# A four-layer vision kernel: layer 0's opening reordered, and layer 3's softmax sums made by ScalarE

**Profile.** One profiled execution on the slowest core, in us unless ns is written; L12 is line 12 of the kernel. 1 busy time (PEld: TensorE's weight loads), 2 busy tenths in 40 slices (PEclk: granted clock), 3 DMA queues, 4 the chain that ended last, 5 costly groups with the idle time before them and its releaser, 6 DMA issues. The chain is left out here.

```text
span 635.6 us, 15494 instructions; the slowest of 8 cores (632.2 to 635.6 us)
## 1 busy us (share of the span) xinstructions
PE 566.7 (89%) x5663; PEld 510.4 (80%) x5663; DVE 474.9 (75%) x663; ACT 357.4 (56%) x490; POOL 365.9 (58%) x225
## 2 busy tenths in 40 slices
PE   5868989899999999999999999978898686888876
PEld 4537989899999999999999999955786465566565
DVE  2876999998999999888888888766763575263644
ACT  4364665576776577557656765453664633463344
POOL 2119998799999999999999998310101312002010
PEclk9778999899999999999999999999998978999999
DMA  8200000000000000000000000056000000081000
GB/s 238 70 1 1 2 1 1 2 3 1 3 2 1 1 2 2 2 2 2 2 2 2 2 2 1 2 199 198 1 2 18 1 5 4 2 257 78 1 1 18
DMA packets 2521, 17.95 MB, mean 28 GB/s; under 512 B 784, under 2 KB 1168, under 8 KB 1936
## 3 DMA queue, kind: packets, MB, share of 16 engines
q1 hardware_dynamic: 2448, 16.97, 8.3%
HBM read 16.70 MB, written 0.26 MB: 27 GB/s over the span
## 5 line engine op out<-in xcount | busy, mean ns | idle before, releaser
L740 PE MATMUL l_banks<-l_vs,l_wgt_t 128*128 128x88 f32 x2304 | 348.5, 260 | 3.7 <-DVE l_picked L976 3.4
L740 PEld LDWEIGHTS l_banks<-l_vs,l_wgt_t 128*128 128x128 f32 x2304 | 346.5, 192 | 5.2 <-issue 5.1
L881 POOL TENSOR_TENSOR l_wgt<-l_hx,l_hy 128x1024 f32<-128x1024 f32 x144 | 307.7, 2154 | 26.2 <-PE l_banks L722 22.0
L722 PE MATMUL l_banks<-cst,l_wgt 128*128 128x128 f32 x1152 | 313.4, 274 | 2.9 <-POOL l_wgt L881 2.9
L821 ACT ACTIVATE l_wgt_t<-l_banks 128x1024 f32<-128x1024 f32 x144 | 147.6, 1025 | 125.1 <-PE l_banks L740 121.8
L722 PEld LDWEIGHTS l_banks<-cst,l_wgt 128*128 128x128 f32 x1152 | 203.9, 177 | 4.0 <-issue 4.0
L976 DVE TENSOR_TENSOR l_picked<-l_banks,l_pick 128x704 f32<-128x704 f32 x144 | 127.3, 884 | 35.6 <-PE l_banks L740 35.0
L982 DVE TENSOR_REDUCE l_core<-l_picked 128x8 f32<-128x792 f32 x128 | 123.5, 966 | 0.0
L948 DVE TENSOR_TENSOR l_hx<-l_om,cst 128x1152 f32<-128x1152 f32 x32 | 48.7, 1524 | 0.0
L803 ACT ACTIVATE l_hx<-l_hx 128x1152 f32<-128x1152 f32 x32 | 37.1, 1160 | 8.2 <-DVE l_hx L948 8.0
L808 ACT ACTIVATE l_hx<-l_hx 128x1152 f32<-128x1152 f32 x32 | 37.0, 1158 | 0.2
(11 more groups left out here) (400 smaller groups left out, 782.9 us busy)
## 6 DMA issues: line engine op xcount, KB each, us to landing
bands<-in_bands SPq DMA_DIRECT2D x1, 6144.0 KB, 22.0
conv<-in_conv SPq DMA_DIRECT2D x1, 4096.0 KB, 19.9
late<-in_late SPq DMA_DIRECT2D x1, 2496.0 KB, 15.1
conv<-in_conv SPq DMA_DIRECT2D x1, 1024.0 KB, 6.5
cst<-in_cst SPq DMA_DIRECT2D x1, 876.5 KB, 9.3
x<-in_x SPq DMA_DIRECT2D x2, 256.0 KB, 4.4
early<-in_early SPq DMA_DIRECT2D x1, 344.0 KB, 5.4
rows<-in_rows SPq DMA_DIRECT2D x1, 344.0 KB, 6.6
```

The source lines that it names most:

```text
L722: last = pe.transpose(flip[n % 2][:, p, :], wgt[:, n % 3, p].rearrange("t r x -> t (r x)"), const(cst, "ident"))
L740: last = pe.matmul(val[n % 2][:, p, 0:SC], wgt_t[:, n % 2, p, :], vs[:, g].rearrange("p c k -> p (c k)"), start=True, stop=True)
L881: pool.tensor_tensor(wgt[:, n % 3], hx[:, i % 2, u * UP:(u + 1) * UP, :].unsqueeze(2).broadcast_to([P, UP, STRIP, W]), hy[:, i % 2, u * UP ...
```

**Old kernel.**

| what | value |
| --- | --- |
| time, median of 3 | 635.86 us (635.57 to 636.48) |
| profiled execution's own time | 637.11 us |
| its span, slowest core | 635.6 us (cores: 632.2 to 635.6) |
| TensorE busy | 566.7 us (89%) |
| VectorE busy | 474.9 us (75%) |
| ScalarE busy | 357.4 us (56%) |
| GpSimd busy | 365.9 us (58%) |

**Computes.**

```python
# layer 0 (deformable convolution), x: (4, 128, 32, 32) f32, G = 16 groups, 9 points each
xn = ln(xh, ln1_g, ln1_b); xproj = xn @ inp_w + inp_b
x1 = gelu(ln(depthwise3x3(xn) + dw_b, dwln_g, dwln_b))
offset = x1 @ off_w + off_b
m = softmax((x1 @ mask_w + mask_b).reshape(B, H, W, G, 9), -1)
xh = xh + (sample_bilinear(xproj, offset) * m).sum(points) @ out_w + out_b
xh = xh + gelu(ln(xh) @ mlp_w1 + mlp_b1) @ mlp_w2 + mlp_b2
# layer 1: attention over all 1024 tokens; layer 2: window attention, 9x9 convolution, mlp
# layer 3: queries of every token; keys of 4x4 patches (heads 0-3) and of 8x8 patches (heads 4-7)
attn = softmax(q @ k.T * SCALE, -1); o = attn @ v
out = concat(o1, o2) @ wo + bo + x
out = out + gelu(ln(out) @ w1 + b1) @ w2 + b2
```

**Modification.** Layer 0: one more tap on TensorE; biases laid out by ScalarE from two small sums of GpSimd; part 0's largest value, subtraction and exponential ahead of the second half's norm; 16 points of the x hats (`opening`) made first; part 1's scaling and rounding on ScalarE. `norm_mlp`: the square-root table loaded ahead of the square, the second half's rounded input made by VectorE, and GpSimd's side work held until the first half's input is split. Layer 3: the exponential in five pieces, four of them accumulating their sums.

```diff
 # Located (layer 0)
-        return [scaled, bounded, raised, rounded, row_in_strip, largest, less, sums, inverse] + [shares] * part
+        if part:
+            return [largest, less, row_in_strip, sums, inverse, shares]
+        return [scaled, bounded, raised, rounded, row_in_strip, largest, less, sums, inverse]
+    def act_steps(self, act, part, om_read):
...
+        def scaled():
+            act.wait_ge(om_read, NT)
+            act.activation(k, py, ACT.Relu, scale=1.0 / STEP, bias=self.half).then_inc(self.k_scaled, 1)
+        def bounded():
+            act.activation(k, k, ACT.Relu, scale=-1.0, bias=self.top_strip).then_inc(self.k_bounded, 1)
+        def raised():
+            act.activation(k, k, ACT.Identity, scale=-1.0, bias=self.up).then_inc(self.k_raised, 1)
+        def rounded():
+            act.activation(k, k, ACT.Identity, bias=self.down).then_inc(self.k_rounded, 1)
...
 # conv_layer
-    first_pe = K0 * K0 - 3
+    first_pe = K0 * K0 - 4
...
-                convolve(1, pe_taps[:1])
+                convolve(1, pe_taps[:2])
                 norm2.spreads(pe, 0)
                 norm2.spreads(pe, 1)
-                convolve(1, pe_taps[1:])
+                convolve(1, pe_taps[2:])
...
 # conv_layer, ScalarE
+                def lay_out_biases():
+                    act.wait_ge(loads.early, 3 * 16)
+                    act.activation(om[:, :, 2 * GP:3 * GP], spread("L0_offmask_b", 2 * GP), ACT.Copy).then_inc(bias_ready, 1)
+                    act.wait_ge(base_ready, 2)
+                    act.activation(om[:, :, 0:GP], base[:, 0].unsqueeze(1).broadcast_to([P, NT, GP]), ACT.Copy).then_inc(bias_ready, 1)
+                    for t in range(NT):
+                        act.activation(om[:, t, GP:2 * GP], base[:, 1], ACT.Identity, bias=const(cst, "iota_x", t * TILE // W, 1)).then_inc(bias_ready, 1)
...
                 begin(1)
+                lay_out_biases()
...
-                others = {2 * HU - 2: lambda: located.exponentials(act, 1)}
+                others = {HU + 1: lambda: located.exponentials(act, 1)}
+                others.update(zip((0, 1, 7, 8), located.act_steps(act, 1, om_read)))
...
+                def opening():
+                    d = hx[:, 0, 0:OPENING]
+                    act.wait_ge(opening_dx, 1)
+                    act.activation(d, d, ACT.Abs).then_inc(opening_abs, 1)
+                    act.wait_ge(opening_abs, 1)
+                    act.activation(d, d, ACT.Relu, scale=-1.0, bias=1.0).then_inc(opening_hx, 1)
+                located.exponentials(act, 0)
                 hat_y(0)
+                opening()
+                for n in range(2, PARTS):
+                    norm2.finish(act, n)
                 for piece in range(PIECES):
-                    if piece == PIECES - 1:
-                        for n in range(2, PARTS):
-                            norm2.finish(act, n)
-                        located.exponentials(act, 0)
                     size_x(0, piece)
                     hat_x(0, piece)
 # conv_layer, GpSimd
-                pool.tensor_tensor(om[:, :, 0:GP], spread("L0_offmask_b", 0), ..., ALU.add).then_inc(bias_ready, 1)
-                pool.tensor_tensor(om[:, :, GP:2 * GP], spread("L0_offmask_b", GP), ..., ALU.add).then_inc(bias_ready, 1)
-                pool.tensor_copy(om[:, :, 2 * GP:3 * GP], spread("L0_offmask_b", 2 * GP)).then_inc(bias_ready, 1)
+                for k, grid in enumerate(("grid_x", "grid_y")):
+                    pool.tensor_tensor(base[:, k], row(rows, "L0_offmask_b", k * GP, GP), const(cst, grid, 0, GP), ALU.add).then_inc(base_ready, 1)
...
-                    pool.wait_ge(hx_ready, i * PIECES + ((u + 1) * UP - 1) // PP + 1)
+                    if (n + 1) * UP <= OPENING:
+                        pool.wait_ge(opening_hx, 1)
+                    else:
+                        pool.wait_ge(hx_ready, i * PIECES + ((u + 1) * UP - 1) // PP + 1)
 # conv_layer, VectorE
-                convolve(1, dve_taps[:4])
+                convolve(1, dve_taps)
                 norm2.inverse(dve, 0)
                 norm2.inverse(dve, 1)
-                convolve(1, dve_taps[4:])
+                dve.wait_ge(loads.early, 3 * 16)
+                dve.wait_ge(projected_ready, 1)
+                add_bias(0)
                 norm2.scale(dve, 0)
                 norm2.scale(dve, 1)
...
-                others = dict(zip((1, 3, 5, 7, 8, 10, 12, HU + 10, HU + 12, HU + 14), located.dve_steps(dve, 1)))
+                others = dict(zip((4, HU - 1, HU + 4, HU + 8, 2 * HU + 3, 2 * HU + 5), located.dve_steps(dve, 1)))
...
                 begin = located.dve_steps(dve, 0)
-                for step in begin[:5]:
+                for step in begin[:-2]:
                     step()
+                for n in range(2, PARTS):
+                    norm2.inverse(dve, n)
+                opening()
+                for n in range(2, PARTS):
+                    norm2.scale(dve, n)
                 for piece in range(PIECES):
                     distance_x(0, piece)
-                for n in range(2, PARTS):
-                    norm2.inverse(dve, n)
-                for step in begin[5:-2]:
-                    step()
-                for n in range(2, PARTS):
-                    norm2.scale(dve, n)
                 for t in range(first, NT):
                     places_of(t)
 # norm_mlp
+                    pool.wait_ge(x_low, 1)
                     aside(pool)
...
+                ph.table(act, ACT.Sqrt, const(cst, "ident", 0, 1))
                 norm.square(act, 0)
...
-                gelu(0, 0)
-                gelu(0, 1)
-                act.wait_ge(norm.scaled, 1)
-                act.activation(xs[0][:, 1, :], normed[1], ACT.Identity, bias=ahead.shift).then_inc(x_high, 1)
-                for m in range(2, MT):
-                    gelu(0, m)
...
+                    dve.tensor_scalar(xs[0][:, n, :], normed[n], ahead.shift, None, ALU.add).then_inc(x_high, 1)
...
                 norm.scale(dve, 0)
-                hidden(0, 0)
+                dve.wait_ge(norm.scaled, 1)
+                high_x(1)
                 low_x(1)
-                for m in range(1, MT):
+                for m in range(MT):
                     hidden(0, m)
 # patch_attention (layer 3): flips and sums wait for (NH2 + 1) * (n + 1) exponentials
-                    for br, p in enumerate(branches(prob[:, j])):
-                        dve.tensor_reduce(stat[:, j, 1, br], p, AX.X if br == 0 else AX.XY, ALU.add).then_inc(sum_ready, 1)
+                    dve.tensor_reduce(stat[:, j, 1, 1], branches(prob[:, j])[1], AX.XY, ALU.add).then_inc(sum_ready, 1)
...
                 def exp(n):
+                    j = n % 2
                     act.wait_ge(less_max, 2 * (n + 1))
-                    act.activation(prob[:, n % 2, :], prob[:, n % 2, :], ACT.Exp).then_inc(exp_ready, 1)
+                    if n >= 2:
+                        act.wait_ge(rsum_ready, n - 1)
+                    for h in range(NH2):
+                        p = prob[:, j, h * KEYS1:(h + 1) * KEYS1]
+                        act.activation(p, p, ACT.Exp, accum_out=stat[:, j, 1, 0, h:h + 1]).then_inc(exp_ready, 1)
+                    act.activation(prob[:, j, S1:SCORES], prob[:, j, S1:SCORES], ACT.Exp).then_inc(exp_ready, 1)
```

More of the change, by code:

```diff
@@ L105 @@
     NROW += _k
-CST = [("ident", P), ("mean", 1), ("centre", P), ("grid_x", GP), ("grid_y", NT * GP), ("iota_x", W), ("iota_r", STRIP),
+CST = [("ident", P), ("mean", 1), ("centre", P), ("grid_x", GP), ("grid_y", GP), ("iota_x", W), ("strips", 4), ("iota_r", STRIP),
        ("iota_s", NS), ("pair", 2), ("half1", NH2), ("half2", NH2), ("vhead1", NH2 * C // 2), ("vhead2", C // 2),
@@ L132, in constants @@
     gy = (p // W)[:, None, None] + np.tile(lin, K0)[None, None, :] + np.zeros((1, G, 1)) + 1
-    rows_before = np.arange(NT) * (TILE // W)
     put("grid_x", gx)
-    put("grid_y", rows_before[None, :, None] + gy.reshape(P, 1, GP))
+    put("grid_y", gy)
     put("iota_x", np.arange(W)[None])
+    put("strips", np.array([0.5, NS + 1, NS + ROUND, -ROUND])[None])
     put("iota_r", np.arange(STRIP)[None])
@@ L445, in _, with high_x @@
                 ph.table(act, ACT.Gelu, const(cst, "ident", 0, 1))
-                gelu(0, 0)
-                gelu(0, 1)
-                act.wait_ge(norm.scaled, 1)
-                act.activation(xs[0][:, 1, :], normed[1], ACT.Identity, bias=ahead.shift).then_inc(x_high, 1)
-                for m in range(2, MT):
-                    gelu(0, m)
-                for m in range(MT):
-                    gelu(1, m)
+                for n in range(2):
+                    for m in range(MT):
+                        gelu(n, m)
             @block.vector
             def _(dve):
+                def high_x(n):
+                    dve.tensor_scalar(xs[0][:, n, :], normed[n], ahead.shift, None, ALU.add).then_inc(x_high, 1)
                 def low_x(n):
@@ L471, in add @@
```

(74 more changed lines are left out.)

2 lines of the change are left out of this document (removed).

**After the run.** Change in run time: -1.2%.

The kernel with the change takes 630.39 us (median of 4 runs, 628.15 to 641.26) against 636.17 us before (635.57 to 638.46): a ratio of 0.9883, 95% interval 0.9852 to 0.9914, so about 7.4 us less. The profiled execution after took 629.89 us; its span is 628.4 us.

What follows compares the result with a forecast made beforehand. The prediction took TensorE to bound the kernel in layer 0's sampling loop, held back by a late start and, early on, by a busy VectorE. It summed 635.9 - 10 (layer 0) + 3 (layer 3) = 629 us, range 625 to 634.

Steps and rivals of the forecast that it cites:

- Weights from about 41 us: Opening of layer 0's sampling loop: GpSimd forms the first weights from about 41 us, against 47.69 before.
- three wide additions: Layer 0's opening: the change was said to take three wide additions away from GpSimd.
- The offset products and their reads then bind, end near 48, and the loop starts 6 us earlier: Layer 0's opening: offset products and eight reads bind, ending near 48 instead of 50; loop starts about 6 us earlier.
- Rounding leaves VectorE and saves most of another 4 us: Layer 0's loop: rounding of the other six tiles leaves VectorE, saving most of another 4 us while VectorE binds.
- About 10 us in all for layer 0: Layer 0's sampling: earlier loop start and rounding off VectorE together save about 10 us.
- The rival that the forecast named: VectorE still binds early units; early start brings only 3 us, ScalarE's longer chain costs 5: 638 us (slower: chance 0.09).
- Layer 3's exponentials cost 3 us: Layer 3's attention: ScalarE's chain becomes the longer one, costing 0.7 us per tile, about 3 us over four tiles.
- The perceptrons' edits are worth nothing: Perceptrons: the edits were put at nothing, with VectorE busy to its end.
- VectorE is busy to its end: Perceptrons: the reason given for putting the gain of their edits at nothing.
- 629 us in all: Whole kernel: 635.9 - 10 + 3 = 629 us, range 625 to 634; chance 0.85 of faster by over 0.2%.

**Why the forecast total held though its terms did not.**

The main cause of the gain is layer 0's sampling stage: it ends 7.4 us earlier on the median core, and 7.0 of the 7.2 us by which the slowest core ends earlier are there already when its loop ends. From VectorE's first read of the offset products to the loop's last product, a length that leaves out how early a core begins, the stage takes 370.5 us where it took 376.2. In the kernel before, with only the rounding on ScalarE and the new units for part 1's other steps, it took 370.9 us, and with the new opening alone 373.3: 5.3 and 2.9 us by themselves, 5.7 together. That the forecast's total came so near is luck in part, since terms were wrong in both directions.

- *Weights from about 41 us.* Right: 41.8 on the median core, 6 us sooner, and 43.2 on the slowest. (Of GpSimd's "three wide additions" that went, one was a copy.)
- *The offset products and their reads then bind, end near 48, and the loop starts 6 us earlier.* That they bind is right: with the last four tiles' products made early, without the second half's features, the first product came 1.8 us sooner behind the first read. It is the products that set the pace; the slowest core's reads take 0.61 us each and wait 0.83 us for their product. The size failed. The last read ended at 49.7 us on the median core, since from the first read to the start of the last it is still 15.8 us, 16.1 before; and the first product came at 51.5, 3.3 us earlier than before. The sum took the weights' lead for the loop's lead, and left out the rest of the turn and the copy, 1.8 us from the end of the last read to the first product.
- *Rounding leaves VectorE and saves most of another 4 us.* The loop itself became 3.3 us shorter (first to last product 355.7 to 352.4), near the forecast, but its cause was only half named: the saving needs the new units of part 1's other steps, where the forecast had not looked. With the new opening, the steps at their old units and the rounding on ScalarE, the stage took 373.4 us, and 373.3 with the rounding on VectorE too, so on the median core the rounding alone brought nothing; with the new units and the rounding on VectorE it took 372.4. On cores whose granted clock did not fall in the loop, the rounding alone brought 1.5 us and the new units 2.5 more (first to last product 355.1, 353.6 and 351.2). At the old units, part 1's sum (1.04 us) and the normalisation of points (1.14 us) stood between VectorE's picks of units 19 and 20, the picks of units 18 and 21 lay 10.0 us apart where they now lie 7.8 apart, and TensorE waited up to 1.7 us for VectorE.
- *About 10 us in all for layer 0.* 7.4 us. The opening's gain and the loop's do not add (2.9 and 5.3 alone, 5.7 together). In the traces the likely reason is part 1's exponential, which after the change needs a table load of 1.28 us ahead of ScalarE's copy of the weights: TensorE waits 2.34 us there, where it waits 1.06 with the opening of before. On six of eight cores the granted clock then falls, and they need 352.4 us from the first to the last product where the other two need 351.2. Neither was tried by itself. The rival that the forecast named, that VectorE takes the early start back, did not come true: with the new opening alone the start's 2.4 us lasted to the loop's end.
- *Layer 3's exponentials cost 3 us.* The direction is right, the term was three times too large: the attention became 1.0 us longer (21.0 to 22.1), and 20.9 again with the old code. The timeline of its pieces on the slowest core shows why:

```profile
592.15 0.31 ACT L2125 ACTIVATE l3a_prob<-l3a_prob 128x128 f32<-128x128 f32 x1 [1.74 <-DVE l3a_prob L2084]
592.37 0.19 ACT L2125 ACTIVATION_READ_ACCUMULATOR l3a_prob<-l3a_prob 128x1 f32 x1
592.46 0.29 ACT L2125 ACTIVATE l3a_prob<-l3a_prob 128x128 f32<-128x128 f32 x1
...
593.34 0.29 ACT L2126 ACTIVATE l3a_prob<-l3a_prob 128x128 f32<-128x128 f32 x1
```

  Each accumulator read runs beside the exponentials around it, so five exponentials and four reads end 1.48 us after they began (592.15 to 593.63) and not 2.1, the forecast's sum of durations. Against the one exponential of 737 ns that is 0.74 us more on ScalarE. VectorE no longer makes the 686 ns sum: its two sums of a tile took 0.88 us together, the one left takes 0.29, so 0.59 comes back. On core 0 the exponentials of one tile follow those of the tile before after 3.05 to 3.18 us, 2.90 to 2.98 before, which is 0.55 over the three steps; behind the start of the last tile's exponentials, to layer 3's perceptron, it is 11.69 us for 11.20. Together these are the 1.0 us.
- *The perceptrons' edits are worth nothing.* This failed: they gave 2.5 us (1.3, 0.3 and 0.9 in layers 0, 2 and 3), and layers 0 and 3 lost it again without the early table load and GpSimd's wait (22.4 and 16.2 us, against 22.1 and 16.0 before). "VectorE is busy to its end" overlooked that one of its instructions was slow: the first rounding took 2.17 us with GpSimd's sum beside it and 0.49 us once that sum waits. In layer 3 a table load of 1.28 us had come behind the centred product, ahead of the square.
- *629 us in all.* 630.39 was measured, within the range. The errors cancelled: the start was put 2.7 us too high and the loop's saving 0.7; against that, layer 3's cost was put 2 us too high and the perceptrons' 2.5 us were left out. The median core ends 9.4 us earlier, of which 7.2 reach the slowest core.

The Trainium skill, "SBUF — State Buffer", section "SBUF: two separate sides", says that GpSimd and VectorE, the latter in an operation that uses two ports or reads two inputs from SBUF, share a pair of ports under an exclusive lock, held for a whole instruction while the other is fully blocked. The trace agrees in the main: the rounding began 0.02 us after GpSimd's sum of 1.91 us and took 2.17 us where it takes 0.49 alone. It ended 0.28 us behind the sum, so less than its 0.49 us was left to do by then.

**What to carry to other kernels.**

Before adding a saved start to a saved rate, follow the chain past the wait that goes away to the next one (here the offset products and their reads, then a turn and a copy), and price that next one. In a loop whose engines are nearly balanced, which unit an occasional step falls in can matter more than which engine does it (2.5 us against 1.5 here), so look for two such steps between the same pair of loop instructions. Put two edits back one at a time and together, since their gains need not add. When an operation with another function is moved in between two uses of one table on ScalarE, look for the new load and for what waits behind it.

**What the runs showed of the hardware.**

**Cores begin at different pace.** The same 16 products of the first norm, in the kernel after on core 4 and on core 6:

```profile
11.23 2.03 PE L253 MATMUL l_banks<-cst,l_n_rstd 128*128 128x128 f32 x16
```

```profile
13.11 3.76 PE L253 MATMUL l_banks<-cst,l_n_rstd 128*128 128x128 f32 x16
```

Core 4's first read comes at 29.1 us, core 6's at 34.4; core 4 ends 9.1 us ahead of core 6, and the slowest core sets the time. The median core's gain of 9.4 us is therefore worth 7.2. In the kernel before, five cores had the quick pace (2.03 us) and lost it again. TensorE's row from 22 to 32 us, with its granted clock third from the end, on such a core of the kernel before (core 2) and on core 4 after:

```profile
22.00:32.00 10.00, 8.07 (x24) 5.91 (x25) 7.33 (x21) 4.00 (x10) 0.00 (x0) 0.51 0.01 2
```

```profile
22.00:32.00 10.00, 10.00 (x44) 6.49 (x44) 7.88 (x20) 5.26 (x14) 0.00 (x0) 1.00 0.01 2
```

The five have 0.50 to 0.66 there, and their first reads come at 34.0 to 35.6 us, no earlier than on the other three (32.7 to 34.5). With the new opening the granted clock of this stretch is 1.00 on all 48 cores of the six kernels that have it, and the 14 quick cores among them make their first read at 28.1 to 29.7 us. So the one quick core of the kernel after accounts for most of the new spread: the other seven end within 4.6 us of each other. Which edit of the opening keeps the clock up was not tested, and what puts a core into one pace or the other stays open.

**The accumulator read is nearly hidden between exponentials.** It lasts 186 ns on average, but exponentials of 128x128 with a read each follow one another at 0.29 to 0.31 us, about the duration of the exponential alone (297 ns).

**A table load costs what the load takes, in these rows.** 1.28 us, and the exponential starts 1.29 us after the load began (77.07 to 78.36). The Trainium skill, "ScalarE: Activation LUTs", section "What ACT_TABLE_LOAD costs", gives about 1283 ns for the load and about 1380 ns for a drain, 2.66 us a switch. The load agrees; no such drain stands between the load and the exponential here. Nor does one stand ahead of a load, as the opening of the slowest core after the change shows, where ScalarE does not wait:

```profile
42.18 0.63 ACT L880 ACTIVATE l_hx<-l_hx 128x512 f32<-128x512 f32 x1
42.83 1.28 ACT L272 ACT_TABLE_LOAD   x1
44.12 0.91 ACT L272 ACTIVATE l_feat<-l_feat,vecs 128x256 f32<-128x256 f32 x2
```

The load begins 0.02 us behind the operation ahead of it and costs its 1.28 us alone, so the measurement decides.
